# Row copies of a graph attention kernel: all by SyncE, three partitions to a copy

## The edit

Before, the rows of the first five units (`HEAD = 5`) are placed by GpSimd and those of the other 13 by SyncE, with one copy for each of the three partitions and each piece of up to 16 tiles. After, SyncE places the rows of all units, and one copy carries all three partitions of a piece. The size of a piece stays at up to 16 tiles. The four semaphores `head_ld` are gone and the counts follow.

```diff
-HEAD = 5
...
         def rows_due(u, i):
-            return 16 * R * sum(len(row_pieces(v)) > i for v in range(HEAD if u >= HEAD else 0, u + 1))
-
-        def rows_sem(u, i):
-            return head_ld[i] if u < HEAD else rows_ld[i]
+            return 16 * sum(len(row_pieces(v)) > i for v in range(u + 1))
...
             def place_rows(u):
                 sp.wait_ge(rowst_in, u + 1)
                 for i, (_, at, n) in enumerate(row_pieces(u)):
-                    for k in range(R):
-                        sp.dma_start(off[J + k:J + k + 1, at:at + n * IB].rearrange("k (t i) -> k t i", i=IB),
-                                     rowst[k:k + 1, :].unsqueeze(1).to_broadcast([1, n, IB])).then_inc(rows_ld[i], 16)
+                    sp.dma_start(off[J:P, at:at + n * IB].rearrange("k (t i) -> k t i", i=IB),
+                                 rowst[:, :].unsqueeze(1).to_broadcast([R, n, IB])).then_inc(rows_ld[i], 16)
...
-                if u >= HEAD:
-                    place_rows(u)
+                place_rows(u)
...
-            def place_rows(u):
-                pool.wait_ge(rowst_in, u + 1)
-                for i, (_, at, n) in enumerate(row_pieces(u)):
-                    for k in range(R):
-                        pool.dma_start(off[J + k:J + k + 1, at:at + n * IB].rearrange("k (t i) -> k t i", i=IB),
-                                     rowst[k:k + 1, :].unsqueeze(1).to_broadcast([1, n, IB])).then_inc(head_ld[i], 16)
...
-                for u in range(HEAD):
-                    if q == first_pair(u + 1) - (u == 0):
-                        place_rows(u)
```

More of the change, by code:

```diff
@@ L225, in gnn_program @@
         rows_ld = [sem(f"rows_ld{i}") for i in range(4)]
-        head_ld = [sem(f"head_ld{i}") for i in range(4)]
         shift_in = sem("shift_in")
@@ L841, in take_rows @@
                     for i in range(len(row_pieces(u - 1))):
-                        act.wait_ge(rows_sem(u - 1, i), rows_due(u - 1, i))
+                        act.wait_ge(rows_ld[i], rows_due(u - 1, i))
                 A.copy(rowst[:, :], turn_r).then_inc(rowst_in, 1)
@@ L999, in add @@
                     if t == g - first_pair(u) * PAIR:
-                        pe.wait_ge(rows_sem(u, i), rows_due(u, i))
+                        pe.wait_ge(rows_ld[i], rows_due(u, i))
                 if by_vector(g):
```

## The program it belongs to

```python
# layer 0
scores = (x @ W @ a1)[:, None] + (ent @ W @ a2)[None, :]
e = where(scores > 0, scores, 0.2 * scores)
e = where(adj > 0, e, -9e15)
h = elu(softmax(e, axis=1) @ ent + x)
x = layernorm(x + h)
# layer 1
a = (adj == 1)
x1 = (a @ x) / a.sum(axis=1, keepdims=True)
x = layernorm(x + concatenate([x1, x], 1) @ weight + bias)
```

## Where the time went without the edit

| | |
|---|---|
| median of 3 runs | 1509.85 us (1506.9 to 1514.44) |
| profiled execution, its own time | 1509.9 us |
| its span | 1508.1 us |
| busy over the span: PE, DVE, ACT, POOL | 91%, 70%, 74%, 22% |
| ACT busy from 200 to 240 us | 23.32 of 40 us, PE clock 0.75 |
| ACT busy from 400 to 1140 us | 710.86 of 740 us, PE clock 0.99 |
| mean DMA busy share, 40 to 80 and 400 to 1140 us | 0.96 and 1.03 |

### Its profile

The page is one execution under the profiler, slowest core; times in us unless marked ns, Lnnn a source line. Parts: engine busy times, 40 slices in busy tenths (PEclk is TensorE's granted clock), DMA queues, the critical chain, the costliest instruction groups (busy, mean ns, idle before and its releaser), DMA issues.

```text
span 1508.1 us, 42640 instructions
## 1 busy us (share of the span) xinstructions
PE 1379.4 (91%) x18576; PEld 719.0 (48%) x18576; DVE 1057.2 (70%) x1690; ACT 1118.2 (74%) x1086; POOL 337.2 (22%) x582
## 2 busy tenths in 40 slices
PE   6689968989999999999999999999999999998896
PEld 3234323334343443434343433433433449998896
DVE  7867887967897799678977988798784642422322
ACT  0689967979999899989998999999999970000000
POOL 1221442232232223222322222223212200000000
PEclk9799979999999999999999999999999999999998
DMA  7978999999999999999999999999999998997970
GB/s 193 185 130 171 203 188 211 189 192 186 207 175 217 196 196 180 224 183 185 201 201 197 180 217 189 210 176 220 179 175 166 213 217 261 309 321 250 304 246 22
DMA packets 134124, 304.12 MB, mean 202 GB/s; under 512 B 29825, under 2 KB 29889, under 8 KB 133681
## 3 DMA queue, kind: packets, MB, share of 16 engines
q0 software_dynamic: 75904, 216.92, 76.8%
q1 hardware_dynamic: 55729, 80.26, 17.9%
q10 hardware_dynamic: 2304, 4.20, 0.8%
HBM read 386.88 MB, written 66.91 MB: 301 GB/s over the span
## 4 chain that ended last, share of the span: by engine, by line
issue 32%; PE 31%; ACT 21%; DVE 13%; DMA 2%; POOL 1%; SPq 0%; ACTq 0%; DVEq 0%; POOLq 0%
PE ps L1019 19%; ACT prob L826 16%; PE ps L1007 8%; DVE best L557 4%; ACT ps L817 4%; DVE off L542 2%; PE ps L1069 2%; DVE ps L564 1%; PE ps L1025 1%; DMA adjb<-adj_t 1%; PE ps L955 1%; DMA off<-rowst 1%; DVE edge L552 1%; PE ps L990 1%; POOL off L426 1%
## 5 line engine op out<-in xcount | busy, mean ns | idle before, releaser
L826 ACT ACTIVATE prob<-ps,t_lo 125x1024 f32<-125x1024 f32 x528 | 579.4, 1100 | 60.6 <-PE ps L1007 59.4
L1019 PE MATMUL ps<-prob,ent 125*32 125x256 f32 x8448 | 573.9, 390 | 14.7 <-ACT denT L835 14.7
L817 ACT ACTIVATE ps<-s_bc,t_hi 125x1024 f32<-125x1024 f32 x477 | 533.1, 1118 | 14.9
L1019 PEld LDWEIGHTS ps<-prob,ent 125*32 125x32 f32 x8448 | 222.5, 110 | 338.1 <-issue 177.2
L1007 PE MATMUL ps<-off,negrow 128*128 128x512 bf16 x1056 | 324.6, 390 | 52.2 <-DVE ps L564 19.8
L1019 PE MATMUL ps<-prob,ones 125*32 125x256 f32 x4224 | 328.5, 383 | 0.0
L557 DVE TENSOR_TENSOR best<-best,off 125x2048 bf16<-125x2048 bf16 x264 | 321.1, 1216 | 1.1
L542 DVE TENSOR_SCALAR off<-adjb,code 125x1024 bf16<-125x1024 bf16 x528 | 237.6, 491 | 65.7 <-PE ps L1007 46.8
L437 POOL DMA_DIRECT2D edges<-edge x214 | 116.0, 542 | 666.9 <-DVE edge L552 662.8
L1069 PE MATMUL ps<-adjb,off 125*128 125x129 f16 x4224 | 244.8, 221 | 8.6 <-DVE ps L788 8.6
L1069 PEld LDWEIGHTS ps<-adjb,off 125*128 125x128 fp8e4 x4224 | 244.1, 98 | 9.0 <-issue 8.9
(11 more groups left out here) (122 smaller groups left out, 472.2 us busy)
## 6 DMA issues: line engine op xcount, KB each, us to landing
adjb<-adj_t POOLq DMA_DIRECT2D x264, 512.0 KB, 11.2
edges<-edge POOLq DMA_DIRECT2D x231, 256.0 KB, 9.2
off<-edges SPq DMA_DIRECT2D x77, 768.0 KB, 5.1
edge<-adj_t POOLq DMA_DIRECT2D x33, 512.0 KB, 11.0
s_bc<-s_row SPq DMA_DIRECT2D x8, 512.0 KB, 8.4
ent<-ent_t SPq DMA_DIRECT2D x2, 1056.0 KB, 6.8
x_d<-x SPq DMA_DIRECT2D x8, 260.0 KB, 9.3
xs<-x_t SPq DMA_DIRECT2D x8, 256.0 KB, 12.8
```

What stands on the lines that cost most here:

```text
L817: A.activation(score[g % 2][0:J], s_bc[0:J, b % 2, :], ACT.Relu, bias=t_hi[0:J, jt:jt + 1]).then_inc(relu_in, 1)
L826: A.activation(prob[0:J, g % PROBS, :], score[g % 2][0:J], ACT.Exp, bias=t_lo[0:J, jt:jt + 1]).then_inc(prob_in, 1)
L1019: ins = M(ps[r * COL:(r + 1) * COL, 4 + k // 2, k % 2 * QUART:(k % 2 + 1) * QUART], side, pr[:, r * QUART:(r + 1) * QUART], start=fresh an ...
```

## Timing with the edit

New time over old: 1.0167, so slower.

The kernel after the change took 1532.68 us at the median of four runs (1528.44 to 1543.55), the kernel before 1510.26 us in the same session: ratio 1.0167, 95% interval 1.0144 to 1.0189. It is slower by 22 us. (The two medians alone give 1.0148, inside that interval; ratios here are those of the record and can differ a little from the quotient of the medians.)

What follows compares the result with a forecast made beforehand. ScalarE, 96% busy from 400 to 1140 us, was taken to set the pace, with time to win only in the first 240 us. Terms 3 + 6 + 1 = 10 us gave 1500 us, range 1491 to 1511.

Steps and rivals of the forecast that it cites:

- SyncE in place of GpSimd wins 3 us of TensorE's wait for rows: First five units: SyncE issues right after ScalarE's copy, 1 to 2 us won at first and fifth, some 3 us in all.
- GpSimd, freed of nine issues, sends the loads earlier, worth 6 to 7 us: First 240 us: adjacency loads no longer behind row copies, some 6 us, plus perhaps 1 us from GpSimd's block 0 waits.
- In the later units nothing changes, as a copy landing later would not be missed: 400 to 1140 us: ScalarE sets the pace, fewer SyncE issues save nothing, copies a few microseconds later cost nothing.
- The way to the other side: Five openings: three-partition copies land 5 us later on fewer DMA engines, lower clock, about 1520 us; chance of slower 0.08.

## Looking back

### Why the prediction was wrong

The forecast was 1500 us, 10 us faster; measured were 1532.68 us against 1510.26, 22 us slower.

**The main cause.** A row copy of three partitions and up to 16 tiles hands up to 16 packets at a time to each of three DMA rings (a ring being the part of an issuer's copies that one DMA engine carries), where a copy of one partition had spread over up to 16 rings. This made the adjacency loads beside it late, and is the largest single loss: 12.3 of the 23.8 us by which the profiled execution grew. With the new form in the 13 later units alone the kernel took 1517.83 us against 1507.43, nearly half of the loss: adjacency loads landed in 16.3 us at the median instead of 11.3, VectorE waited 39.4 us for them where it had waited for none, its relus came late (TensorE waited 22.1 us for them instead of 14.1), and the later units took 872.7 instead of 864.4 us (876.6 with the whole change; the other 3.9 us are not explained, and kernels without such copies vary here by 5 us among themselves). That it is the burst and not the three partitions is shown by the same copies cut to one tile each, which took 1507.41 us against 1508.65, with loads in 10.0 us. It is not the pace of the issues alone either: copies of three tiles, issued over 14 us of a unit where the kernel before took 10, still had the loads land in 13.3 us. The number of rings can be read from the trace: each ring that carries a part of a SyncE copy ends it with a packet of 4 bytes to the semaphore. SyncE's queue has 3565 such packets before and 2419 after. The Trainium skill's page "DMA: Bandwidth & Descriptors", section "Why a DMA increments its semaphore by 16 and not by 1", says that a copy uses the largest number of engines up to 16 that divides the slowest dimension (not counting dimensions of size one) of both sides. By this rule the sum is 1284 for the 108 SyncE copies of before and 3 x 46 = 138 after, a difference of 1146, and the traces have exactly that. The same section says that SyncE's copies take the lowest-numbered engines; the traces don't number the engines, so no run here shows which three they were. That the same packets in copies of three tiles, spread over 14 us of a unit, cost about a third of what they cost over 3 us (2.7 and 8.4 us beyond the 864.4 of before) fits rings that have little room: the DMA engines are busy all the time in this stage (share 1.01 to 1.03), and the loads stayed late for the rest of the unit. This last step is argued, not isolated.

**The second cause is the issuer.** With all rows issued by SyncE, but one partition to a copy, the kernel took 1519.29 us against 1507.43, 11.9 us more; so in all it weighs as much as the form, but it is made of two losses. The program's end came later, as GpSimd's closing DRAIN took 10.77 us in place of 5.38 (5.4 us). And the rows of the five head units took 48.9 us in all from ScalarE's copy to TensorE, against 34.3 us through GpSimd. Together with the 10.4 us of the form in the later units this gives 22.3 us, about the whole of the loss, which leaves little for the form in the head. That agrees with the run that added it where SyncE issues, 1.6 us (1520.94 against 1519.29); where GpSimd issues, it cost 7.4 us (1525.21 against 1517.83).

Why SyncE's rows took longer is open in part. GpSimd, working in order, had sent no loads while it waited for ScalarE's copy (38.8 us over the five openings), so its rows met emptier DMA engines: from the second to the fourth unit their busy share in the five microseconds after ScalarE's copy was 0.58, 0.56 and 0.16, with SyncE as issuer 1.07, 1.06 and 0.94, and the rows came 2.9, 3.5 and 3.5 us later. At the first unit, where the engines were equally busy (1.09 and 1.07), the difference was 0.7 us. That speaks for the loads, which the change had set free, as a large part of the delay. But at the fifth unit the engines were full with either issuer (1.02 and 0.98) and SyncE's rows still came 4.0 us later, about the spread of that unit from one execution to another. No run holds the loads back with SyncE as issuer, so the part of the queue itself is not isolated.

Point by point:

- *SyncE in place of GpSimd wins 3 us of TensorE's wait for rows.* This step failed first. It counted the time until the issue and took the landing as equal. Even the issue had little to win: GpSimd was standing ready for ScalarE's copy at each of the five openings (its 3.27 us of idle time at the fifth ended with that copy) and issued 0.29 us behind it. With the change SyncE issued at once (copy done at 44.06 us, issue at 44.09), but the wait grew from 13.6 to 36.3 us. With the old form and SyncE as issuer, the second unit's rows took 8.2 us from the first issue, where GpSimd's took 5.1.
- *GpSimd, freed of nine issues, sends the loads earlier, worth 6 to 7 us.* The first half of the mechanism was right: VectorE's wait for loads in the first 280 us fell from 18.0 to 4.6 us, and the 7.5 us stall at 228 us is gone. Nothing of it reached the end: the head stage grew by 5.8 us, since the rows now came later than the work that the loads fed. The step missed that the loads sent earlier run beside the rows.
- *In the later units nothing changes, as a copy landing later would not be missed.* The rows were indeed not waited for. The step failed in looking only at who waits for the copies: they share their rings with the loads, and these had been on time by a small margin. It cost 12.3 us between 280 and 1140 us.
- *The way to the other side: three partitions use fewer DMA engines, rows land 5 us later at five openings, 1520 us.* The sign was right, with a chance of 8%, the cause only in part. Rows came 18.8 us later over five openings (53.1 against 34.3), 3.8 us each, of which the head lost 5.8 us net. But 14.6 us of it came with the issuer; the three partitions added 4.2 us, under 1 us to an opening. And the price left out the loads of the later units and the end. That its 1520 us is nearer to the measured time than the forecast is not a sign that its sum was right.
- *The end of the program* was in no term: 5.4 us behind the last store.

### What to carry to other kernels

Fewer issues are not fewer or cheaper transfers: before joining copies, look at the outermost dimension that is left, since it sets how many DMA rings carry the copy, and at what else runs on these rings. A copy that nobody waits for can still hold up the loads beside it; where the DMA engines are busy all the time, many short copies paced over 24 us cost nothing here (so long as TensorE did not outrun them: 36 to 39 issues a unit made it wait 6.7 us) and a burst of the same bytes cost 8 us. Price an issuer by the time from issue to landing in the same stage, not by when it is free to issue, and ask what its waiting in order holds back: a pause in the loads had kept the way clear for the rows.

### What the runs showed of the hardware that had not been expected

- The time from issue to landing of the same short copies went with what else the DMA engines carried. At the second unit GpSimd's rows took 5.1 us from the first issue (70.40 to 75.48) at a DMA busy share of 0.58, SyncE's 8.2 us (70.14 to 78.38) at 1.07. The first packet moved 1.1 us behind GpSimd's issue there and 3.9 us behind SyncE's; at the first unit, where the engines were full with either issuer (1.09 and 1.07), 3.6 and 4.1 us.
- GpSimd's DRAIN at the program's end took 5.38 us in all six traces in which it placed rows, 10.77 us in all three in which it placed none and issued nothing in their place, and 8.32 us with 30 small copies in their place. It runs while other engines still work, and counts only as far as it outlasts them.
- Loads went on landing late long after a burst: with three partitions and up to 16 tiles to a copy their median rose from 8.0 us (issued from 420 to 430 us) to 15.7 us in the ten microseconds in which rows were placed and was still 15.0 us from 450 to 460; in the kernel before the same stretches show 9.8, 12.9 and 10.3 us.
